# Weighted adjacency fill: PSUM sums in a ring of eight banks with one store per window, in place of one store per visit

## The edit

The running sum moves into PSUM. Each window has one of eight banks, the window's number masked with 7, and the matmul of a visit adds into it (`start=False`); the banks are zeroed once by a matmul with zeros. TensorE loads the window numbers of a turn's four visits into registers with no check on three of them, and computes the bank's address from them. The last visit of each window is planned ahead (`win_end`); ScalarE waits for it, copies the bank to one of four SBUF tiles, writes zeros into the bank, and SyncE stores the tile: 392 stores. The spare places in `dense_d` go. Of the four column one-hots of a turn, VectorE makes two in one operation and GpSimd the other two. One-hots have eight (row) and two times four (column) places in place of four. The matmul that nobody reads is gone.

```diff
@@ -50,6 +50,7 @@
 WP = NWIN // 4
 TC, TP = 7, 112
 VISITS = 1176
+SLOTS = 8
 DENSE_AT = 5 * TC * P
 TYPE_W = D + NBASE
 H0 = 4
@@ -142,9 +143,9 @@
     m.v_key, m.v_hi, m.v_w, m.win_no = (m.big[:, at + n * VISITS:at + (n + 1) * VISITS] for n in range(4))
     m.gx_all = sb("gx", [P, RING * K * TAB3])
     m.gx = m.gx_all[:, :].rearrange("p (n k w) -> p n k w", n=RING, k=K)
-    m.v_keep = m.gx_all[:, 2 * VISITS:3 * VISITS]
     m.hi_no = m.gx_all[:, 3 * VISITS:3 * VISITS + HIS]
-    m.v_home = m.gx_all[0:1, VISITS:2 * VISITS].bitcast(I32)
+    m.v_win = m.gx_all[0:1, VISITS:2 * VISITS].bitcast(I32)
+    m.win_end = m.gx_all[0:1, 0:NWIN].bitcast(I32)
     m.gi = sb("gi", [P, 2, RING * K], I32)
     one_hots = sb("oh", [P, RING * K * P])
     m.one_hots = one_hots
@@ -201,7 +202,7 @@
     m.hotT_d = dram("hotT_d", [G, P, K * P])
     m.table_d = {n: dram(f"table_{n}", [NP, w]) for n, w in
                  (("t", 2 * D), ("r", 2 * D), ("g0", TAB3), ("g1", TAB3), ("g2", TAB3))}
-    m.dense_d = dram("dense_d", [(NWIN + RING) * P, HIS])
+    m.dense_d = dram("dense_d", [NWIN * P, HIS])
     soft = (("t", H0), ("g0", H3), ("g1", H3), ("g2", H3))
     m.xs_d = {n: dram(f"xs_{n}", [SL, D]) for n, _ in soft}
     m.logit_d = {n: dram(f"logit_{n}", [SL, h]) for n, h in soft}
@@ -1481,7 +1482,8 @@
     win_at = m.rows[:, 4 * VISITS:4 * VISITS + NWIN]
     win_col, first_col = m.rows[0:WP, 5 * VISITS:5 * VISITS + 4], m.rows[0:WP, 5 * VISITS + 4:5 * VISITS + 8]
     tile_col = m.rows[0:TP, 5 * VISITS + 8:5 * VISITS + 8 + TC]
-    spill, home = m.XT[0:1, 0:VISITS], m.gx[0:1, 0, :, :].rearrange("p k w -> p (k w)")[:, 0:VISITS]
+    at = 5 * VISITS + 128
+    win_last = m.rows[0:1, at:at + NWIN]
 
     def third(n):
         return slice(n * VISITS // 3, (n + 1) * VISITS // 3)
@@ -1507,9 +1509,7 @@
             count(win_col, [[WP, 4]], 0, 1)
             count(tile_col, [[TP, TC]], 0, 1)
             count(visit_no, [[1, VISITS]])
-            count(m.hi_no[:, :], [[1, HIS]])
-            count(spill.rearrange("p (v n) -> p v n", n=RING), [[0, VISITS // RING], [1, RING]], NWIN
-                  ).then_inc(s("counts"), 1)
+            count(m.hi_no[:, :], [[1, HIS]]).then_inc(s("counts"), 1)
 
         @block.vector
         def _(dve):
@@ -1534,7 +1534,11 @@
             nc.vector.tensor_copy(hi_t, src_i).then_inc(s("keys"), 1)
 
             dve.wait_ge(s("firsts"), 1)
+            nc.vector.memset(win_last[:, NWIN - 1:NWIN], float(VISITS))
+            nc.vector.scalar_tensor_tensor(out=win_last[:, 0:NWIN - 1], in0=win_at[0:1, 1:NWIN], scalar=1.0 / WIN,
+                                           in1=m.ps[0:1, 4, 1:NWIN], op0=ALU.mult, op1=ALU.add)
             step(nc.vector.tensor_tensor(first_col, m.ps[0:WP, 3, 0:4], win_col, ALU.add))
+            nc.vector.tensor_copy(m.win_end[:, :], win_last)
             for j in range(4):
                 ins = nc.vector.tensor_scalar(masks[:, j, :], visit_no[0:WP, :], first_col[:, j:j + 1], None, ALU.is_ge)
             ins.then_inc(s("masks"), 1)
@@ -1546,13 +1550,7 @@
             for c in range(TC):
                 ins = nc.vector.tensor_scalar(picks[c], tile_of[0:TP, :], tile_col[:, c:c + 1], None, ALU.is_equal)
             ins.then_inc(s("picks"), 1)
-            nc.vector.memset(m.v_keep[:, 0:1], 0.0)
-            step(nc.vector.tensor_tensor(m.v_keep[:, 1:VISITS], win_no[:, 1:VISITS], win_no[:, 0:VISITS - 1], ALU.is_equal))
-            step(nc.vector.tensor_tensor(spill, spill, win_no[0:1, :], ALU.subtract))
-            nc.vector.tensor_copy(home[:, VISITS - 1:VISITS], win_no[0:1, VISITS - 1:VISITS])
-            step(nc.vector.tensor_tensor(spill[:, 0:VISITS - 1], spill[:, 0:VISITS - 1], m.v_keep[0:1, 1:VISITS], ALU.mult))
-            step(nc.vector.tensor_tensor(home[:, 0:VISITS - 1], spill[:, 0:VISITS - 1], win_no[0:1, 0:VISITS - 1], ALU.add))
-            nc.vector.tensor_copy(m.v_home[:, :], home)
+            nc.vector.tensor_copy(m.v_win[:, :], win_no[0:1, :])
             dve.wait_ge(s("picked"), 1)
             for k in range(3):
                 nc.vector.scalar_tensor_tensor(out=m.v_key[:, third(k)], in0=win_no[:, third(k)], scalar=-float(P),
@@ -1575,6 +1573,9 @@
                 for c in range(TC):
                     ins = nc.tensor.matmul(m.ps[0:WP, 3, j:j + 1], full[:, c, j * WP:(j + 1) * WP], m.ones[0:TP, 0:1],
                                            start=(c == 0), stop=(c == TC - 1))
+            for c in range(TC):
+                ins = nc.tensor.matmul(m.ps[0:1, 4, 0:NWIN], m.ones[0:TP, 0:1], full[:, c, :], start=(c == 0),
+                                       stop=(c == TC - 1))
             ins.then_inc(s("firsts"), 1)
             pe.wait_ge(s("masks"), 1)
             for k in range(3):
@@ -1604,15 +1605,19 @@
 
 def dense_fill(nc, m):
 
-    spots = m.one_hots[:, 0:RING * P].rearrange("p (n q) -> p n q", n=RING)
-    at = RING * P
-    his = m.one_hots[:, at:at + RING * HIS].rearrange("p (n h) -> p n h", n=RING)
-    sums = m.big[:, 0:RING * HIS].rearrange("p (n h) -> p n h", n=RING)
-    filler = m.iota_b[:, :].unsqueeze(1).to_broadcast([P, K, P])
-    turns = VISITS // RING
-
-    def before(u):
-        return (u + RING - 1) % RING
+    spots = m.one_hots[:, 0:2 * RING * P].rearrange("p (n q) -> p n q", n=2 * RING)
+    his = m.work[:, :, 0:RING * HIS].rearrange("p n (u h) -> p n u h", u=RING)
+    staged = m.big[:, 0:RING * HIS].rearrange("p (n h) -> p n h", n=RING)
+    zeros = m.xl[:, :, :, :].rearrange("p n k d -> p (n k d)")[:, 0:HIS]
+    numbers = m.lin[:, :, 0:2]
+    turns, rounds = VISITS // RING, NWIN // RING
+
+    def in_pairs(eng, turn, count):
+        turn(0, 0)
+        turn(1, 1)
+        with eng.Fori(1, count // 2, 1) as i:
+            turn(2 * i, 0)
+            turn(2 * i + 1, 1)
 
     with ExitStack() as ctx:
         s = Stage(nc, "fill")
@@ -1620,76 +1625,84 @@
 
         @block.vector
         def _(dve):
-            def add(i, u):
-                v = i * RING + u
-                dve.wait_ge(s("made"), v + 1)
-                need(dve, s("summed"), v)
-                need(dve, s(f"stored{u}"), 16 * i)
-                nc.vector.scalar_tensor_tensor(out=sums[:, u, :], in0=sums[:, before(u), :],
-                                               scalar=m.v_keep[:, bass.ds(v, 1)], in1=m.ps[:, u, 0:HIS],
-                                               op0=ALU.mult, op1=ALU.add).then_inc(s("summed"), 1)
-
-            def body(i, u):
-                v = i * RING + u
-                need(dve, s("made"), v - RING + 1)
-                nc.vector.tensor_scalar(spots[:, u, :], m.iota_row[:, :], m.v_key[:, bass.ds(v, 1)],
-                                        m.v_w[:, bass.ds(v, 1)], ALU.is_equal, ALU.mult).then_inc(s("hot"), 1)
-                if u:
-                    add(i, u - 1)
-                elif not isinstance(i, int) or i:
-                    add(i - 1, RING - 1)
-            nc.vector.memset(sums[:, RING - 1, :], 0.0)
-            groups(dve, body, turns)
-            add(turns - 1, RING - 1)
+            def turn(i, odd):
+                v, at = i * RING, odd * RING
+                need(dve, s("made"), v - 2 * RING + 2)
+                nc.vector.tensor_tensor(his[:, odd, 0:2, :], m.hi_no[:, :].unsqueeze(1).to_broadcast([P, 2, HIS]),
+                                        m.v_hi[:, bass.ds(v, 2)].unsqueeze(2).to_broadcast([P, 2, HIS]), ALU.is_equal
+                                        ).then_inc(s("near_high"), 1)
+                for u in range(RING):
+                    if u == 2:
+                        need(dve, s("made"), v - 2 * RING + 4)
+                    nc.vector.tensor_scalar(spots[:, at + u, :], m.iota_row[:, :], m.v_key[:, bass.ds(v + u, 1)],
+                                            m.v_w[:, bass.ds(v + u, 1)], ALU.is_equal, ALU.mult).then_inc(s("spot"), 1)
+            nc.vector.memset(zeros, 0.0).then_inc(s("zeros"), 1)
+            in_pairs(dve, turn, turns)
 
         @block.gpsimd
         def _(pool):
-            numbers = m.lin[:, 0, 0:RING]
-
-            def body(i, u):
-                v = i * RING + u
-                if not u:
-                    need(pool, s("high"), v)
-                    nc.gpsimd.tensor_copy(numbers, m.v_hi[:, bass.ds(v, RING)]).then_inc(s("numbers"), 1)
-                    pool.wait_ge(s("numbers"), i + 1)
-                need(pool, s("made"), v - RING + 1)
-                pool.sem_inc(s("place"), 1)
-                nc.gpsimd.tensor_scalar(his[:, u, :], m.hi_no[:, :], numbers[:, u:u + 1], None, ALU.is_equal
-                                        ).then_inc(s("high"), 1)
-            groups(pool, body, turns)
+            def turn(i, odd):
+                v = i * RING
+                need(pool, s("far_high"), 2 * (i - 1))
+                nc.gpsimd.tensor_copy(numbers[:, odd, :], m.v_hi[:, bass.ds(v + 2, 2)]).then_inc(s("numbers"), 1)
+                pool.wait_ge(s("numbers"), i + 1)
+                for u in (2, 3):
```

(77 more changed lines are left out.)

## The program it belongs to

```python
def _L2_gnn_ref(emb, edge_weight, row, col, num_layers):
    n = emb.shape[0]
    w = edge_weight[:, None]
    X = emb
    for _ in range(num_layers):
        msgs = w * X[col]
        X = jax.ops.segment_sum(msgs, row, num_segments=n)
    return X
...
x = _layernorm(x + _L0_gnn_ref(...), axis=-1)
x = _layernorm(x + _L1_gnn_ref(...), axis=-1)
x = _layernorm(x + _L2_gnn_ref(x, edge_weight, src, dst, 3), axis=-1)
x = _layernorm(x + _L3_gnn_ref(...), axis=-1)
```

## Baseline

| | |
|---|---|
| median of three runs | 9782.73 us |
| the three runs | 9784.34, 9782.73, 9761.97 us |
| span of the profiled execution, first to last instruction | 9784.7 us |
| mean granted clock of TensorE over the span | 0.888 |
| matrix fill in the trace | from 3055 to 4148 us |
| busy over the span | PE 74%, VectorE 64%, GpSimd 49%, ScalarE 9% |

### Profiler output for the unedited kernel

The page is one execution under the profiler, slowest core; times in us unless marked ns, Lnnn a source line. Parts: engine busy times, 40 slices in busy tenths (PEclk is TensorE's granted clock), DMA queues, the critical chain, the costliest instruction groups (busy, mean ns, idle before and its releaser), DMA issues. The chain is left out here.

```text
span 9784.7 us, 183231 instructions
## 1 busy us (share of the span) xinstructions
PE 7267.9 (74%) x30867; PEld 5487.5 (56%) x30868; DVE 6309.0 (64%) x11370; ACT 907.5 (9%) x3742; POOL 4750.2 (49%) x5670
## 2 busy tenths in 40 slices
PE   1899969899997777756666639866663986666388
PEld 1899969788884334313444427644442774444266
DVE  1333356688865777701777867667786776778777
ACT  0222211100010000001000002200000220000012
POOL 0777610477644888800777710077771006777200
PEclk9999999899988999965888869788896987889698
DMA  9444445455531333384777756367775636777564
GB/s 43 112 120 121 118 138 188 118 156 153 152 107 59 108 108 108 114 318 176 185 189 191 195 135 171 104 180 188 192 197 138 168 113 169 189 190 197 140 167 122
DMA packets 1717751, 1476.66 MB, mean 151 GB/s; under 512 B 951333, under 2 KB 1311774, under 8 KB 1717140
## 3 DMA queue, kind: packets, MB, share of 16 engines
q1 hardware_dynamic: 1427508, 891.54, 35.0%
q0 software_dynamic: 163424, 409.43, 16.6%
q10 hardware_dynamic: 126720, 174.54, 4.9%
HBM read 1110.02 MB, written 364.81 MB: 151 GB/s over the span
## 5 line engine op out<-in xcount | busy, mean ns | idle before, releaser
L620 POOL DMA_INDIRECT gx<-table_g,gi x2352 | 2227.6, 947 | 799.2 <-issue 642.7
L859 PE MATMUL ps<-rows,oh 128*128 x5280 | 1728.4, 467 | 1070.5 <-POOLq L597 651.9
L859 PEld LDWEIGHTS ps<-rows,oh 128*128 128x128 f32 x5280 | 1113.2, 227 | 1657.1 <-POOLq L597 855.0
L1196 PE MATMUL ps<-work,oh 128*128 128x273 f32 (+1 forms) x7040 | 1662.8, 405 | 296.5 <-DVE work L1150 251.1
L1196 PEld LDWEIGHTS ps<-work,oh 128*128 128x128 f32 x7040 | 1360.4, 228 | 597.8 <-issue 220.7
L593 POOL COPY gi<-src_i 128x16 int32 (+1 forms) x250 | 51.2, 205 | 2322.5 <-ACTq L694 1669.5
L1150 DVE TENSOR_TENSOR work<-rows,xl 128x1024 f32<-128x1024 f32 (+1 forms) x880 | 872.7, 992 | 473.0 <-PE ps L1196 272.8
L736 DVE TENSOR_TENSOR work<-gx,ps 128x768 f32<-128x768 f32 x660 | 629.9, 954 | 688.5 <-PE ps L861 610.5
L1657 POOL TENSOR_SCALAR oh<-gx,lin 128x196 f32<-128x196 f32 x1176 | 906.2, 785 | 81.7 <-POOL lin L1653 81.2
L1382 PE MATMUL ps<-work,oh 128*128 128x272 f32 x3520 | 861.9, 398 | 45.5 <-issue 32.8
L620 POOL DMA_INDIRECT gx<-table_r,gi x784 | 742.5, 947 | 309.6 <-issue 195.6
(11 more groups left out here) (291 smaller groups left out, 7800.1 us busy)
## 6 DMA issues: line engine op xcount, KB each, us to landing
oh<-hot_d SPq DMA_DIRECT2D x880, 256.0 KB, 2.7
oh<-hotT_d SPq DMA_DIRECT2D x660, 256.0 KB, 3.0
dense_d<-big SPq DMA_DIRECT2D x588, 98.0 KB
dense_d<-big ACTq DMA_DIRECT2D x588, 98.0 KB, 1.8
hotT_d<-ohT SPq DMA_DIRECT2D x220, 256.0 KB
hot_d<-oh ACTq DMA_DIRECT2D x220, 256.0 KB, 2.0
ohT<-hotT_d SPq DMA_DIRECT2D x220, 256.0 KB
xs_g<-gx SPq DMA_DIRECT2D x660, 64.0 KB
```

The costliest lines, as they stand in the source:

```text
L620: pool.indirect_dma_start(m.gx[:, u, k, 0:w], None, table, bass.IndirectOffsetOnAxis(m.gi[:, odd, u * K + k:u * K + k + 1].bitcast(U32), 0 ...
L859: ins = nc.tensor.matmul(to, turned, rows, start=True, stop=not adds)
L1196: ins = nc.tensor.matmul(sums(u), m.oh[:, u, k, :], rhs(u % 2)[:, k, :], start=(k == 0), stop=(k == K - 1))
```

## Timing with the edit

Faster: a run takes 3.8% less time than it did.

| | before | after |
|---|---|---|
| median of four runs | 9775.92 us | 9399.97 us |
| lowest to highest | 9761.97 to 9784.34 us | 9393.89 to 9404.67 us |
| span of the profiled execution | 9784.7 us | 9392.2 us |
| matrix fill in the trace | 3055 to 4148 us, 1093 us | 3051 to 3756 us, 705 us |
| mean granted clock over the span | 0.888 | 0.884 |

The ratio is 0.962 (95% interval 0.9604 to 0.9631): 376 us, 3.8% faster. The spans differ by 392 us. The fill accounts for 388 of them, and the planning ahead of it, which ends 4 us earlier, for the rest.

The account below looks back on a forecast made before the run. GpSimd was taken to bind the fill at 3.72 us a turn, then TensorE at 2.85 us: 2.4 us of matmuls plus partly exposed register work, 840 us for the fill, 250 us less. Forecast 9525 us, range 9390 to 9710 us.

Parts of the forecast that it names:

- GpSimd binds before: Matrix fill: GpSimd's number copy, waiting and four one-hots make up the 3.72 us turn; halving its one-hots gives about 2.2 us.
- VectorE gets room: Matrix fill: VectorE loses four additions, keeps four one-hots, gains one operation of at most 1.0 us: at most 2.4 us a turn.
- TensorE becomes the longest: Matrix fill: TensorE loses the filler and becomes the longest engine, at 2.85 us a turn with part of its register work exposed.
- The size: Matrix fill: 294 turns of 2.85 us make 840 us, 250 us less.
- the matmul term: TensorE in the fill: four matmuls a turn of up to 0.59 us each, 2.4 us.
- Register work: TensorE in the fill: a 0.31 us load and about seven 0.15 us operations, 1.0 us, a turn; a third to half exposed.
- The drain stays behind: Matrix fill: ScalarE's drain of 392 banks should stay behind TensorE's matmuls; no added time was priced.
- The clock, the named way to the other side: Fill without filler: clock may sit at 1.2 GHz, about 4.2 us a turn, kernel about 9925 us; slower given 0.08.

## Looking back

### Why the prediction came out right, and where its sum was off

The main cause: the fill's turn of four visits fell from 3.72 to 2.39 us, 294 times, because the change relieves the two engines that made the one-hots and the sums at once; now TensorE's own instruction queue sets the turn. The kernel went from 9775.92 to 9399.97 us. With the ring of banks but all column one-hots left on GpSimd it took 9697.36 us, 0.7% below the kernel before as it ran beside it (9768.18 us); with the split of the one-hots alone 9878.52 us, 1.4% above it (9744.45 us). Neither part makes the gain, both together, without the matmul that nobody reads, make 3.8%.

- *GpSimd binds before.* Right: its number copy, four one-hots and waits made up 3.72 us, and it waited 0.5 us for TensorE in the whole fill. With all four column one-hots put back on GpSimd in the changed kernel the turn went back to 3.42 us.
- *VectorE gets room.* Right: the prediction allowed it at most 2.4 us a turn; its pair takes 0.57 us and four one-hots 1.25 us, 1.82 us. A fifth one-hot a turn left the time at 9392.85 us. That the split needs this room was not said in the forecast: with the split and without the ring VectorE, which keeps its additions, was busy 78% of the fill and waited a fifth of it for TensorE's products, and the turn grew to 4.08 us (9878.52 us).
- *TensorE becomes the longest.* Right, but by its register work and not by its matmuls. In the changed kernel's trace the register instructions fill TensorE's queue for the whole turn, none that waits for a semaphore starts more than 0.14 us behind the one ahead of it, and the matmuls run beside them. One more register load in the queue added 132 us, 0.49 us a turn (9532.22 us); one load of eight numbers for two turns in place of two loads of four took away 50 us (9349.5 us).
- *The size.* The forecast was 250 us less, the measured gain 376 us. The prediction put 2.4 us of matmuls and 0.45 us of exposed register work into a turn of 2.85 us. Both terms were off, in opposite directions. The step that failed most is the matmul term, four times 0.59 us. That is the time from the start of a matmul's first record to the end of its second, and such spans overlap: eight records ran in 1.59 us, and with 0.33 us for the last, they start 0.18 us apart in the mean. The Trainium skill (Perfetto Trace Analysis, "Tensor Engine Instruction (MATMUL, LD_WEIGHTS)") says that a TensorE record ends at an end estimated from the instruction's size; the trace agrees in so far as records of 0.329 us start 0.18 us apart in the mean.
- *Register work.* The exposed part was 0.59 and 1.02 us in alternate turns, 0.80 us in the mean, nearly twice the 0.45 us assumed, which was the low end of the third to a half of 1.3 us that the prediction named. 1.59 and 0.80 us add up to the 2.39 us. That the time lies within the range, near its lower end of 9390 us, is in part luck, as the two errors offset each other: with the matmul term alone put right, the sum would have given 2.04 us a turn and some 240 us less than was forecast. The forecast took about seven operations of 0.15 us; only one has that length. The others are many and short, 32 to 46 ns, and start 92 to 97 ns apart where one follows another directly, so their count matters and not their recorded length. The branch of the loop, which makes every second turn 0.43 us longer with what goes with it, was missing from the sum. The Trainium skill (Perfetto Trace Analysis, "Sequencer-only Instruction (DRAIN, etc)") says that the profile shows only the execution of such an instruction and not its fetch and decoding; the trace agrees with its 32 ns operations 92 to 97 ns apart.
- *The drain stays behind.* Right: 392 times two copies of 0.32 us, and the profile books no more than 4.3 us of TensorE's idle time to ScalarE in all.
- *The clock, the named way to the other side.* It did not come: the granted clock was 1.00 throughout the changed fill, and no matmul record there took over 0.43 us. The danger was real in this kernel, though. Taking the filler, the matmul that nobody reads, alone out of the kernel before dropped the clock to 0.50 for the whole fill, lengthened a record from 371 to 574 ns and cost 2.3% (9973.68 us, against 9744.45 us beside it). Without filler the clock was 0.50 at a turn of 4.41 us, between 0.92 and 1.00 with the ring and all column one-hots on GpSimd (3.42 us), and 1.00 in the changed kernel (2.39 us) and with the added load (2.88 us). A clock of 0.50 is 1.2 GHz, 1.00 is 2.4 GHz. TensorE's records covered 76% of the time in the one fill and 66% in the changed one. Why the clock stayed up in the changed fill the runs do not settle.

### What to carry to other kernels

When two engines are near the same bound, moving work from the first to the second can be slower until the second is relieved too, as here (9878.52 us alone, against 9744.45 us before); price the parts of a change together and then each alone. After such relief, look in the queue of the engine that became longest: register loads, masks, semaphore values held in registers and loop branches were issued here in one line with its matmuls, and the profile may book that time to the last engine that signalled. A quick test is to add work to the suspected engine: a fifth one-hot on VectorE cost nothing, one register load in TensorE's queue cost 132 us.

### What the runs showed of the hardware beyond what was expected

- A register load on TensorE's queue took 0.306 us for one number, 0.331 us for four and 0.592 us for eight.
- Small register operations of 32 to 46 ns on TensorE's queue started 92 to 97 ns apart where one followed another directly, and TensorE's loop branch took 0.215 us where VectorE's and GpSimd's took 0.056 and 0.045 us.
- A matmul whose result nobody reads held the granted clock at 1.00 in the kernel before; without it the clock stayed at 0.50 for 1.3 ms, with TensorE's records covering 76% of the time.
